# Routing weights broadcast in eight row pieces instead of four, first weights loaded from two queues, and all instruction orders laid anew, in a scan-and-experts layer

**Trace summary.** How to read it: one execution, slowest core, us unless ns; L and a number is a source line. 1 busy time by engine, 2 the same in 40 slices (tenths; PEclk the granted TensorE clock), 3 DMA queues, 4 the chain that set the end, 5 groups by cost and what they waited for, 6 DMA issues and landing times.

```text
span 1478.7 us, 28297 instructions
## 1 busy us (share of the span) xinstructions
PE 1390.2 (94%) x8950; PEld 1167.4 (79%) x8950; DVE 1297.3 (88%) x2444; ACT 1219.0 (82%) x1753; POOL 1193.2 (81%) x655
## 2 busy tenths in 40 slices
...
GB/s 176 159 8 107 66 127 58 145 45 170 46 123 129 43 174 44 172 37 143 88 111 126 32 186 51 138 100 86 121 59 146 37 151 94 83 119 77 67 67 49
DMA packets 88219, 146.40 MB, mean 99 GB/s; under 512 B 11306, under 2 KB 42791, under 8 KB 88071
## 3 DMA queue, kind: packets, MB, share of 16 engines
...
...
## 4 chain that ended last, share of the span: by engine, by line
PE 59%; POOL 9%; DMA 9%; issue 9%; DVE 6%; ACT 5%; SPq 3%; DVEq 0%; POOLq 0%; ACTq 0%
PE eo_bank L1331 16%; PE turn L1265 9%; PE shared L1317 8%; PE shared L1319 8%; PE shared L1318 8%; POOL hb L875 4%; DMA bbc<-b_rows 4%; POOL gated L904 3%; DVE hb L1077 3%; PE shared L1222 3%; DMA wb_mixed<-w_rows 2%; DMA wb<-w_rows 2%; DVE acc L1089 2%; PE shared L1230 1%; PE shared L1293 1%
## 5 line engine op out<-in xcount | busy, mean ns | idle before, releaser
L1077 DVE TENSOR_TENSOR_SCAN hb<-decay,hb 128x512 f32<-128x512 f32 x512 | 607.4, 1213 | 43.8 <-POOL hb L875 36.2
L875 POOL TENSOR_TENSOR hb<-soft,bbc 128x1024 f32<-128x1024 f32 x256 | 605.9, 2383 | 48.0 <-issue 22.1
L1331 PEld LDWEIGHTS eo_bank<-w_sb,gated 128*128 128x128 f32 x3072 | 400.9, 193 | 65.1 <-POOL gated L904 24.7
L1331 PE MATMUL eo_bank<-w_sb,gated 128*128 128x128 f32 x3072 | 424.5, 277 | 18.8 <-POOL gated L904 18.6
L1011 ACT ACTIVATE decay<-delta,a_sb 128x510 f32<-128x510 f32 x512 | 342.6, 687 | 91.2 <-DVE hb L1077 88.5
L928 ACT ACT_TABLE_LOAD x315 | 404.1, 1283 | 5.6
L1089 DVE SCALAR_TENSOR_TENSOR acc<-turn,c_sb,acc 128x256 f32<-128x256 f32 x900 | 381.8, 476 | 16.0 <-PE turn L1265 15.2
L904 POOL TENSOR_TENSOR gated<-gated,wb 128x1024 f32<-128x1024 f32 x128 | 304.3, 2383 | 74.5 <-DVE gated L1159 48.9
L1265 PE MATMUL turn<-ident,hb 128*128 128x128 f32 x2048 | 304.9, 277 | 25.9 <-DVE acc L1089 16.4
L1265 PEld LDWEIGHTS turn<-ident,hb 128*128 128x128 f32 x2048 | 245.3, 143 | 79.1 <-issue 40.3
L1159 DVE TENSOR_TENSOR gated<-shared,s 128x512 f32<-128x512 f32 x384 | 257.3, 682 | 57.2 <-PE shared L1319 41.5
...
## 6 DMA issues: line engine op xcount, KB each, us to landing
bbc<-b_rows SPq DMA_DIRECT2D x128, 512.0 KB, 5.8
wb<-w_rows SPq DMA_DIRECT2D x128, 256.0 KB, 6.6
...
```

Source lines behind the costliest of these rows:

```text
L875: pool.tensor_tensor(hb[:, arg % HB_RING, :, :], du[:, h, :].unsqueeze(1).broadcast_to((P, GN, TOK)), bbc[:, r, :].rearrange("p (n t) -> p ...
L1077: dve.tensor_tensor_scan(states, decay_bank[i][:, :], states, 0.0, ALU.mult, ALU.add)\
L1331: mm = pe.matmul(eo_bank[:, blk * P:(blk + 1) * P], gated[:, k % GATED_RING, blk * P:(blk + 1) * P], w3_sb[:, k, :], start=(arg == 0 and k ...
```

**Old kernel.**

- median of three runs: 1477.82 us
- the profiled execution: 1480.54 us, its span 1478.7 us
- PE busy: 1390.2 us (94%)
- DVE busy: 1297.3 us (88%)
- ACT busy: 1219.0 us (82%)
- POOL busy: 1193.2 us (81%)
- mean load of the DMA engines: 99 GB/s over the span

**Task.**

```python
x_and_res = layernorm(x) @ W_in                     # 128 -> 2 x 256
u, res = silu(x_and_res[..., :256]), x_and_res[..., 256:]
delta = softplus(u @ W_delta + b_delta)
Bm, Cm = u @ W_B, u @ W_C                           # 16 states each
# per token: h = exp(delta * A) * h + delta * B * u ;  y = sum_n h_n C_n
x = x + ((y + u * D) * silu(res)) @ W_out
g = layernorm(x) @ Wg.T + routing_bias              # 8 experts, best 4, softmax over them
eo_e = (silu(z @ W1_e.T) * (z @ W2_e.T)) @ W3_e.T   # z = layernorm(x), 341 hidden units
x = x + eo_shared + sum_e weight_e * eo_e
```

**Patch.**

`SPANS` gets eight entries instead of four, and a fifth field, the first unit inside the expert's last 85. Each mixed `wbc` now issues eight transfers for the same 512 KB, and W3's mixed rows are loaded in eight transfers. POOL's mixed `wmul` waits for eight semaphores instead of four. The partitions of the pieces were 85, 43, 42 and 85; they are 80, 5, 32, 11, 32, 10, 80 and 5. The row of each unit in its tile stays the same.

W1 is now loaded from ACT's own queue, right after its first table load, and only W2 stays on SP, so x of tile 1 follows six transfers instead of twelve.

Six waits of ACT for buffers now name the PE step that last read a buffer, and no longer a later copy or reader on another engine.

All five orders are laid anew: the same steps on the same engines in another sequence, moved by a few places. On DVE `0:split` now stands ahead of `0:c`.

```diff
-SPANS = [(0, 0, REST, 0), (0, REST, P, 1), (1, 0, 2 * REST - P, 1), (1, 2 * REST - P, 3 * REST - P, 2)]
+SPANS = [(0, 0, 80, 0, 0), (0, 80, 85, 0, 80), (0, 85, 117, 1, 0), (0, 117, 128, 1, 32),
+         (1, 0, 32, 1, 43), (1, 32, 42, 1, 75), (1, 42, 122, 2, 0), (1, 122, 127, 2, 80)]
...
+        def load_halves(eng, dst, src, landed, cleared):
+
+            eng.wait_ge(blank, cleared)
+            by_group = dst.rearrange("p (g c) -> p g c", g=GROUPS)
+            src_of = src.rearrange("p (g i c) -> p g i c", g=GROUPS, i=GROUP)
+            for grp in range(GROUPS):
+                eng.dma_start(by_group[:, grp, 0:GROUP * WHOLE].rearrange("p (i c) -> p i c", i=GROUP),
+                              src_of[:, grp, :, 0:WHOLE]).then_inc(landed, 16)
+                eng.dma_start(by_group[:, grp, GROUP * WHOLE:GROUP * HID].rearrange("p (i c) -> p i c", i=GROUP),
+                              src_of[:, grp, :, WHOLE:]).then_inc(landed, 16)
...
-                            load_w1_w2()
+                            load_halves(sp_eng, stage2, w2_all, w2_in, 2)
...
-                            for part, (tile, lo, hi, i) in enumerate(SPANS):
+                            for part, (tile, lo, hi, i, _) in enumerate(SPANS):
...
-                        wait_if(act, xnT_ready, t)
+                        wait_if(act, full["xT"], t)
...
-                        wait_if(act, xl_ready, t)
+                        wait_if(act, full["x1T"], t)
...
             act.preload_act_table_set(EXP_TABLE)
+            load_halves(act, stage, w1_all, w1_in, 1)
             act.wait_ge(a_in, 16)
```

The orders of SP, POOL and ACT where they matter below, before and after:

```diff
 SP
-1:bbc.3.4 2:b_out.0 0:w_out.0 0:wbc.0 1:bbc.5 0:wbc.1.2 1:bbc.6 0:wbc.3.4.5 1:bbc.7 2:bbc.0.1.2
+1:bbc.4.5 0:w_out.0 0:wbc.0.1 2:b_out.0 0:wbc.2 1:bbc.6 0:wbc.3.4 1:bbc.7 0:wbc.5 2:bbc.0.1
 POOL
-1:dbu.7.8.9.10.11 4:rstd.0 1:dbu.12 0:wmul.0 1:dbu.13.14.15 2:delta.0
+1:dbu.7.8.9.10.11 4:rstd.0 0:wmul.0 1:dbu.12.13.14.15 2:delta.0
 ACT
-0:soft.0 1:xn.0 1:xT.0 0:decay1.0 0:decay0.0 1:wi.0.1 0:decay0.1 1:bt.0 0:decay1.1
+0:soft.0 1:xn.0 0:decay1.0 0:decay0.0 0:ud.1 1:xT.0 1:wi.0.1 0:decay0.1 1:bt.0 0:decay1.1
 DVE
-0:ln.0 1:ln.0 0:c.0 0:split.0.1 0:scan0.0
+0:ln.0 1:ln.0 0:split.0.1 0:c.0 0:scan0.0
```

More of the change, by code:

```diff
@@ L61 @@
 SP_ORDER = """
[L62 to L85, removed]
+0:load_x.0 1:load_x.0 0:b_out.0 0:bbc.0.1.2.3 0:load_cur.0 2:load_x.0 0:bbc.4 1:b_out.0 0:bbc.5.6.7 1:bbc.0 3:load_x.0
+1:bbc.1.2.3 4:load_x.0 1:bbc.4.5 0:w_out.0 0:wbc.0.1 2:b_out.0 0:wbc.2 1:bbc.6 0:wbc.3.4 1:bbc.7 0:wbc.5 2:bbc.0.1
@@ new lines @@
+1:load_cur.0 2:bbc.2 0:wbc.6.7 2:bbc.3 0:wbc.8 2:bbc.4.5 0:wbc.9 2:load_cur.0 0:wbc.10 2:bbc.6.7 5:load_x.0 1:w_out.0
+1:wbc.0.1 3:b_out.0 3:bbc.0 0:store.0 1:wbc.2 3:bbc.1 1:wbc.3.4.5.6 3:bbc.2 1:wbc.7 3:bbc.3 1:wbc.8 3:bbc.4 1:wbc.9
+3:bbc.5.6.7 1:wbc.10 6:load_x.0 2:w_out.0 2:wbc.0 4:b_out.0 3:load_cur.0 2:wbc.1.2.3 1:store.0 4:bbc.0 2:wbc.4.5
+4:bbc.1.2.3 2:wbc.6 4:bbc.4 2:wbc.7 4:bbc.5 2:wbc.8 4:bbc.6.7 2:wbc.9.10 3:w_out.0 3:wbc.0.1.2.3 7:load_x.0 5:b_out.0
+3:wbc.4 5:bbc.0 3:wbc.5 5:bbc.1 2:store.0 5:bbc.2.3.4 3:wbc.6 4:load_cur.0 5:bbc.5 3:wbc.7.8.9.10 5:bbc.6 8:load_x.0
@@ new lines @@
+5:bbc.7 4:w_out.0 4:wbc.0.1 6:b_out.0 6:bbc.0.1 4:wbc.2 6:bbc.2 4:wbc.3.4 6:bbc.3.4 4:wbc.5.6.7.8 3:store.0 4:wbc.9
+5:load_cur.0 6:bbc.5.6 4:wbc.10 6:bbc.7 9:load_x.0 5:w_out.0 5:wbc.0.1.2 4:store.0 7:b_out.0 7:bbc.0 5:wbc.3 7:bbc.1
+5:wbc.4.5 7:bbc.2 5:wbc.6 7:bbc.3 5:wbc.7 7:bbc.4 5:wbc.8 7:bbc.5 5:wbc.9 7:bbc.6 6:load_cur.0 5:wbc.10 7:bbc.7
+10:load_x.0 6:w_out.0 6:wbc.0 8:b_out.0 8:bbc.0 6:wbc.1.2 8:bbc.1 6:wbc.3.4 5:store.0 6:wbc.5 7:load_cur.0 8:bbc.2
+6:wbc.6.7.8 8:bbc.3.4.5 6:wbc.9.10 8:bbc.6 11:load_x.0 7:w_out.0 8:bbc.7 7:wbc.0 9:b_out.0 7:wbc.1 8:load_cur.0
@@ new lines @@
+7:wbc.2 6:store.0 9:bbc.0 7:wbc.3 9:bbc.1 7:wbc.4.5 9:bbc.2 7:wbc.6 9:bbc.3 7:wbc.7.8.9 9:bbc.4.5.6 7:wbc.10 9:bbc.7
+12:load_x.0 8:w_out.0 8:wbc.0 10:b_out.0 8:wbc.1 10:bbc.0 8:wbc.2.3 10:bbc.1 7:store.0 8:wbc.4 10:bbc.2 9:load_cur.0
+10:bbc.3 8:wbc.5 10:bbc.4.5 8:wbc.6.7.8.9.10 13:load_x.0 10:bbc.6 9:w_out.0 10:bbc.7 9:wbc.0.1 11:b_out.0 8:store.0
+11:bbc.0 9:wbc.2 11:bbc.1.2 10:load_cur.0 9:wbc.3 11:bbc.3.4 9:wbc.4.5.6.7 11:bbc.5 9:wbc.8 11:bbc.6.7 9:wbc.9.10
+14:load_x.0 10:w_out.0 10:wbc.0.1.2.3 12:b_out.0 12:bbc.0 10:wbc.4 12:bbc.1 10:wbc.5 12:bbc.2.3 9:store.0 10:wbc.6.7.8
@@ new lines @@
+12:bbc.4 10:wbc.9 11:load_cur.0 12:bbc.5 10:wbc.10 15:load_x.0 12:bbc.6 11:w_out.0 12:bbc.7 11:wbc.0.1 10:store.0
+13:b_out.0 12:load_cur.0 13:bbc.0 11:wbc.2.3.4.5 13:bbc.1 11:wbc.6.7 13:bbc.2 11:wbc.8 13:bbc.3.4 11:wbc.9 13:bbc.5.6
+11:wbc.10 12:w_out.0 13:bbc.7 12:wbc.0 11:store.0 12:wbc.1.2.3 14:b_out.0 12:wbc.4 13:load_cur.0 14:bbc.0 12:wbc.5
+14:bbc.1.2 12:wbc.6 14:bbc.3 12:wbc.7 14:bbc.4 12:wbc.8.9 14:bbc.5 14:load_cur.0 12:wbc.10 14:bbc.6.7 13:w_out.0
+13:wbc.0.1 15:b_out.0 15:bbc.0 13:wbc.2 15:bbc.1.2 13:wbc.3.4.5 15:bbc.3 12:store.0 13:wbc.6 15:bbc.4 13:wbc.7.8.9
@@ L86 @@
+15:bbc.5 13:wbc.10 15:bbc.6.7 14:w_out.0 14:wbc.0.1.2 15:load_cur.0 13:store.0 14:wbc.3.4.5.6.7.8.9.10 15:w_out.0
+15:wbc.0.1.2.3.4.5.6 14:store.0 15:wbc.7.8.9.10 15:store.0
 """
 PE_ORDER = """
[L88 to L90 removed]
@@ L91 @@
[L91 to L100, removed]
@@ L458 @@
+15:scan0.13 15:sum.21 14:gated.8.9 15:sum.22 14:gated.10 15:scan0.14 15:sum.23 14:gated.11 15:sum.24 15:scan1.15
+15:sum.25 14:gated.12.13 15:scan0.15 15:sum.26 14:gated.14 15:sum.27.28 14:gated.15.16 15:sum.29.30 14:gated.17
+15:sum.31 15:z.0.1 14:gated.18.19 15:x1.0 15:x1s.0 14:gated.20.21.22 15:xl.0 14:gated.23 15:ga.0 15:gb.0 15:gc.0
+15:gd.0 15:ginv.0 15:gated.0.1.2 14:out.0 15:gated.3.4.5.6.7.8.9.10.11.12.13.14.15.16.17.18.19.20.21.22.23 15:out.0
 """
 POOL_ORDER = """
-0:rstd.0 1:rstd.0 0:delta.0 0:du.0 0:dbu.0.1.2.3.4.5.6.7.8.9.10.11.12.13.14 2:rstd.0 0:dbu.15 0:ymul.0 3:rstd.0
```

800 lines of the change are left out of this document (398 added, 402 removed).

**Outcome.** The kernel now needs 2.5% less time.

| | median, us | runs | ratio to the kernel before on the same chip | span of the profiled execution |
|---|---|---|---|---|
| before | 1478.19 | 4 | | 1478.7 |
| after | 1441.16 | 4 | 0.9745 (0.9719 to 0.977) | 1439.7 |

A forecast was written before the change was run, and what follows sets the result against it. PE was taken as the bound from 168 us on. Terms of -2.0, -5.9 and -6.0 us (-13.9) took 1480.54 to 1466.6 us; with the median 2.7 lower, 1464 us was forecast, 8-in-10 range 1449 to 1476.

The forecast's parts named there:

- The bound: From 168 to 1440 us PE is busy 1241.62 of 1272 us and bounds; only 30.4 us idle can be won.
- W1 on ACT's queue: At the start, x of tile 1 reaches DVE 3.0 us earlier, bounds 2.0 and 4.0; counted as -2.0 us.
- the first term: Gain at the start from issuing W1 on ACT's queue: -2.0 us (0 to -3.5).
- SP's order around `w_out`: From 128 to 168 us, earlier `bbc` loads end POOL's waits and DVE's gaps: -5.9 us, bounds -2 and -9.
- Eight pieces: Mixed loads land 6 us after the last issue, easing PE's stalls after 200 us: -6.0 us, bounds 0 and -15.
- More than that: PE's residual stalls halve (-15) and clock lost from 128 to 168 us returns (-9): 1452 us, chance 0.19.
- The rival from the Trainium skill: Mixed-load pieces, being small transfers, serialize and finish no sooner than now: 1474 us, chance 0.06.
- slower: Each of 48 mixed steps holds SP's queue 1.3 us longer, ahead of `bbc` or `wb`: 1490 us, chance 0.08.
- Start only: The first two gains hold, but new orders leave PE the same 30 us after 168: 1470 us, chance 0.22.
- nothing: The start's lead is given back after 168 us as PE waits for DVE's sums: 1478 us, chance 0.07.
- the serialized pieces: Mixed-load pieces finish one after another no sooner than now: 1474 us, chance 0.06.

The follow-up runs named there:

- the split experiment: DVE's split of W1 moved ahead of ln of tile 1, into DVE's idle stretch, against the changed kernel: 1439.0 us, and 1439.43 us in another group.
- the second trace: The changed kernel, nothing edited, traced again on another chip: span 1443.4 us.
- the lopsided eight: Mixed loads cut into 43, 42, 32, 11, 31, 11, 80 and 5 partitions, against the kernel before: 1465.53 us, ratio 0.9886.

**Why the prediction was wrong, step by step.**

**The bound: right.** PE from 168 us on; what the start won in the split experiment arrived whole, within the spread of two traces. `2:delta` started at 166.68 us, just past the 161 to 166 that I had named.

**W1 on ACT's queue: the step failed.** x of tile 1 was to reach DVE 3 us sooner, and came 0.75 us sooner (1.70 in the second trace):

```profile
3.86 0.85 SPq L720 DMA_DIRECT2D bd_sb<-b_delta_dram  x1
...
4.70 1.45 ACTq L701 DMA_DIRECT2D gated<-w_all_dram  x1
...
7.67 0.23 ACT L1023 ACTIVATE a_sb<-a_sb 128x32 f32<-128x32 f32 x1 [5.68 <-DMA a_sb<-a_log_dram]
...
18.87 0.87 DVE L1034 BATCH_NORM_STATS2 stats_x<-x_in 128x6 f32<-128x128 f32 x4 [10.76 <-DMA x_in<-x_dram]
...
41.37 8.67 DVE L1075 TENSOR_TENSOR_SCAN hb<-decay,hb 128x512 f32<-128x512 f32 x7 [1.59 <-ACT decay L1008]
```

I worked out how many bytes would fit in the hole, and not what else used the queues. Both slowed, to 0.85 us an issue and more, so that SP issued x at 12.54 us and not at 9.4 to 9.9. The small loads took 5.1 to 6.4 us to land instead of 1.8 to 3.1, and ACT stood 5.68 us in front of one of 16 KB, which held `0:xn` back by 1 us, the price that I had named and set aside. In the second trace ACT stood 4.68 us there and `0:xn` was not late. The decay that was to follow at 38.7 us came at 40.65, and the scan at 41.37 waited for one. By `1:delta` the first term is +0.8 us in one trace and -0.5 in the other, and the two kernels with the old start differ by 1.3 us there: it is nothing that can be told, where I had -2.0.

**SP's order around `w_out`: right in size, half right in cause.** I said -5.9 us; `2:delta` minus `1:delta` fell from 69.5 to 63.5 us, -6.0. The size is partly luck. POOL's waits after, beside the earlier trace rows:

```profile
139.48 2.36 POOL L901 TENSOR_TENSOR gated<-gated,wb 128x1024 f32<-128x1024 f32 x1 [1.24 <-DMA wb<-w_rows]
145.94 4.68 POOL L872 TENSOR_TENSOR hb<-soft,bbc 128x1024 f32<-128x1024 f32 x2 [4.11 <-DMA bbc<-b_rows]
156.05 4.67 POOL L872 TENSOR_TENSOR hb<-soft,bbc 128x1024 f32<-128x1024 f32 x2 [5.43 <-PE turn L1263]
```

The 7.07 us wait is gone as said, and DVE's idle time in the 40 us fell from 5.9 to 1.4 us. But a wait of 4.11 us is left where I had none over 3, and POOL was through at 160.7 us and not at 153. And the pieces alone, under the old orders, with that wait of POOL still there at 7.27 us, brought this stretch to 64.5 us, -5.0, and the new orders with the old pieces to 65.6, -3.9, with POOL waiting 9.39 us for the `bbc` behind the mixed load. Either part gives most of it and the two overlap. So with the pieces alone DVE got by with the first wait; that it had felt the second, for the `bbc` behind the mixed load, is what fits, though no run changed that load alone.

**Eight pieces: the step failed, and it is most of the error.** I took a landing of 6 us after the last issue; the pieces landed 2.9 us (80 partitions) and 2.7 us (32) after their own. Worse, I counted PE's loss as three stalls whose releaser was a `wmul` that waited for a mixed load, 6.0 us. I left out the other 5.6 us of PE's waits for `wmul`, 8.7 us of waits for `gated` and 5.9 us for sums, and followed none of them back. I left out the low clock after a stall in this term. With the -6.0 us I had -15 as the bound; it was 34 us (39.0 less the 5.2 at `2:delta`), and 29 by the second trace. The pieces alone gave 27.6 of these. So the term was too small by a factor of about five, and that is the step that failed: the price of a late load was read where PE waits for its direct reader. It should have been read by following each late load forward. POOL's own waits don't give the price either. They sum to 58 us before, to 49 after, 40 with the pieces alone, and 62 with the lopsided eight, which were 15 us faster than before.

**The rivals.** "More than that" had the right direction and 1452 us, and named PE's stalls as the place; 15 us for them was still under half. The rival from the Trainium skill, "DMA: Bandwidth & Descriptors", section "Rules for kernel authors", by which a transfer under 64 KB is mostly overhead, did not come true here: cutting one 86 KB piece into 64 and 22 KB (80 rows to 40 on the first engine) gave the whole 34 us of that group. Nothing was slower, though one sign of that rival came: POOL's waits for `wb` grew from 24.6 to 37.8 us. "Start only", "nothing" and the serialized pieces are out, since the pieces alone gave 31 us.
